# A wider row pitch in scratch memory and 2 KB packets for the loads of an embedding kernel

**Trace summary.** The page is one execution under the profiler, slowest core; times in us unless marked ns, Lnnn a source line. Parts: engine busy times, 40 slices in busy tenths (PEclk is TensorE's granted clock), DMA queues, the critical chain, the costliest instruction groups (busy, mean ns, idle before and its releaser), DMA issues.

```text
span 739.1 us, 8517 instructions
## 1 busy us (share of the span) xinstructions
PE 688.7 (93%) x2276; PEld 432.3 (58%) x2276; DVE 611.9 (83%) x421; ACT 415.8 (56%) x548; POOL 602.0 (81%) x378
## 2 busy tenths in 40 slices
PE   0448889999999999999999999999999999999998
PEld 0114556666666666666666666666666666666664
DVE  1239869999999999999999999999999999997860
ACT  0205636566666556656666656756666655665442
POOL 5526699899999999999999999999999997666550
PEclk9977989999999999999999999999999999999999
DMA  5898999999999999888889888888889988744200
GB/s 141 184 194 179 216 207 231 212 203 210 206 207 207 207 217 199 192 199 192 197 196 216 198 197 186 194 183 202 192 192 210 210 197 196 172 103 97 58 0 1
DMA packets 78462, 133.04 MB, mean 180 GB/s; under 512 B 42526, under 2 KB 45854, under 8 KB 70382
## 3 DMA queue, kind: packets, MB, share of 16 engines
q1 hardware_dynamic: 67632, 127.40, 77.3%
q0 software_dynamic: 5120, 2.63, 2.2%
q10 hardware_dynamic: 5694, 2.83, 1.5%
HBM read 95.07 MB, written 4.20 MB: 134 GB/s over the span
## 4 chain that ended last, share of the span: by engine, by line
PE 87%; POOL 5%; DMA 5%; issue 2%; ACT 0%; ACTq 0%; SPq 0%; POOLq 0%
PE acc L448 38%; PE acc L453 16%; PE acc L454 15%; PE acc L455 15%; POOL rows L416 3%; DMA fields<-rows 3%; POOL zl L404 2%; DMA rows<-table_dram,idx 2%; PE acc L736 1%; DMA idx_base<-idx_base_dram 1%; PE xr L731 0%; PE xr L728 0%; PE acc L743 0%; PE zv L731 0%; PE zv L728 0%
## 5 line engine op out<-in xcount | busy, mean ns | idle before, releaser
L404 POOL TENSOR_TENSOR zl<-z,zh 128x1024 fp32r<-128x1024 f32 x186 | 443.2, 2391 | 49.2 <-ACT zh L316 45.5
L448 PE MATMUL acc<-z,raw 128*128 128x512 f32 (+1 forms) x728 | 349.7, 602 | 42.0 <-DVE z L373 42.0
L373 DVE TENSOR_TENSOR z<-xr,h 128x2048 f32<-128x2048 f32 (+1 forms) x160 | 297.4, 1860 | 35.6 <-ACT xr L299 19.2
L316 ACT ACTIVATE zh<-z 128x1024 fp32r<-128x1024 f32 x186 | 196.8, 1058 | 141.8 <-DVE z L373 99.4
L448 PEld LDWEIGHTS acc<-z,raw 128*128 128x128 f32 (+1 forms) x728 | 140.2, 193 | 148.0 <-issue 116.8
L453 PE MATMUL acc<-zh,w1h 128*128 128x512 f32 x384 | 204.1, 532 | 5.6 <-POOL zl L404 5.6
L373 DVE TENSOR_TENSOR z<-xr,r 120x2048 f32<-120x2048 f32 x64 | 126.4, 2015 | 40.8 <-DMA r<-fields 35.9
L454 PE MATMUL acc<-zh,w1l 128*128 128x512 f32 x384 | 152.9, 398 | 0.0
L455 PE MATMUL acc<-zl,w1h 128*128 128x512 f32 x384 | 152.8, 398 | 0.0
L416 POOL DMA_INDIRECT rows<-table_dram,idx_slot x130 | 124.9, 961 | 24.2 <-issue 21.4
L453 PEld LDWEIGHTS acc<-zh,w1h 128*128 128x128 f32 x384 | 73.1, 190 | 50.8 <-issue 28.7
(11 more groups left out here) (38 smaller groups left out, 220.0 us busy)
## 6 DMA issues: line engine op xcount, KB each, us to landing
x<-fields SPq DMA_DIRECT2D x32, 1280.0 KB, 8.6
h<-hd SPq DMA_DIRECT2D x128, 256.0 KB, 6.1
r<-fields SPq DMA_DIRECT2D x32, 768.0 KB
s<-fields SPq DMA_DIRECT2D x64, 192.0 KB
r<-fields SPq DMA_DIRECT2D x32, 192.0 KB
s<-fields SPq DMA_DIRECT2D x64, 48.0 KB
fields<-rows SPq DMA_DIRECT2D x27, 80.0 KB
rows<-table_dram,idx_slot POOLq DMA_INDIRECT x130
```

Of the source, the lines that this page charges most:

```text
L316: act.activation(zh[0:p, at, :, :], source, ACT.Copy).then_inc(high_done, 1)
L373: dve.tensor_tensor(to, x, other, ALU.mult).then_inc(mul_done, 1)
L404: pool.tensor_tensor(zl[0:p, at, :, :], z[0:p, z_slot(k, first):z_slot(k, first) + 2, :], zh[0:p, at, :, :].bitcast(f32), ALU.subtract).th ...
L448: mm = pe.matmul(acc, raw[:, place * S0:(place + 1) * S0], z[0:p, z_slot(k, b), :], start=start, stop=stop)
```

**Old kernel.**

| | before |
|---|---|
| median time, us | 739.09 (738.39 to 739.93) |
| the profiled execution: time / span, us | 740.94 / 739.1 |
| TensorE busy | 688.7 us (93%) |
| VectorE busy | 611.9 us (83%) |
| GpSimd busy | 602.0 us (81%) |
| ScalarE busy | 415.8 us (56%) |
| DMA packets, MB, mean rate | 78462, 133.04 MB, 180 GB/s |
| packets under 512 B / under 2 KB / under 8 KB | 42526 / 45854 / 70382 |

**Reference program.**

```python
e = stack([tbl_f[ids[:, f]] for f in range(40)], axis=1)            # 512 x 40 x 32
h0 = relu(einsum('bid,bjd,ijs->bsd', x, x, W0) + b0)                # 128 outputs per (b, d)
next_hidden, direct0 = h0[:, :64], h0[:, 64:]
direct1 = relu(einsum('bid,bjd,ijs->bsd', x, next_hidden, W1) + b1)
z = sum(concatenate([direct0, direct1], axis=1), axis=-1)           # 512 x 192
h = concatenate([z, dense_ctx], axis=1)
y = relu(relu(h @ W_top1 + b_top1) @ W_top2 + b_top2) @ W_top3
```

**Change tried.** Each row of the scratch memory now starts 17 x 2 KB = 34 KB after the one before it, and only the first 2 KB are used. A store is eight transfers, one for each group of 8 field rows. The pair rows `r0` are loaded in eight transfers of 2 KB packets in place of two of 8 KB packets, and the fields `x1` in five of 2 KB packets in place of one of 10 KB packets. The waits count accordingly.

```diff
+PITCH = 17 * COLS
...
-    fields = nc.dram_tensor("fields", [CHUNKS * EXT, COLS], f32, kind="Internal").ap()
+    fields = nc.dram_tensor("fields", [CHUNKS * EXT, PITCH], f32, kind="Internal").ap()
...
         def store_fields(sp, cit, q):
-            chunk = scratch(fields, cit, q, EXT).rearrange("f (b d) -> (f b) d", d=D)
+            chunk = scratch(fields, cit, q, EXT)[:, 0:COLS].rearrange("(g f) (b d) -> f b g d", f=FG, d=D)
             sp.wait_ge(gathered[q], 16 * GATHERS * (cit + 1))
-            sp.dma_start(chunk[0:F * CB, :].rearrange("(g p) d -> p g d", p=128),
-                         rows[:, q, :].rearrange("p (g d) -> p g d", d=D)).then_inc(stored[q], 16)
-            sp.dma_start(chunk[F * CB:EXT * CB, :].rearrange("(g p) d -> p g d", p=128),
-                         rows[:, q, 0:WRAP * CB // 128 * D].rearrange("p (g d) -> p g d", d=D)).then_inc(stored[q], 16)
+            for g in range(EXT // FG):
+                at = g % GATHERS
+                sp.dma_start(chunk[:, :, g, :], rows[:, q, at * D:(at + 1) * D]).then_inc(stored[q], 16)
...
             for first, n in PARTS0:
-                windows = bass.AP(tensor=chunk.tensor, offset=chunk.offset + (4 + first) * COLS,
-                                  ap=[[COLS, n], [STRIDE * COLS, BLOCKS], [1, 4 * COLS]])
-                sp.dma_start(r0[first * BLOCKS:(first + n) * BLOCKS, q, :, :].rearrange("p r n -> p (r n)"),
-                             windows).then_inc(r0_loaded[q], 16)
+                for r in range(4):
+                    windows = bass.AP(tensor=chunk.tensor, offset=chunk.offset + (4 + r + first) * PITCH,
+                                      ap=[[PITCH, n], [STRIDE * PITCH, BLOCKS], [1, COLS]])
+                    sp.dma_start(r0[first * BLOCKS:(first + n) * BLOCKS, q, r, :], windows).then_inc(r0_loaded[q], 16)
...
-            sp.dma_start(x1[:, q, :], chunk[0:F, :].rearrange("(u a) n -> u (a n)", a=XA)
-                         .unsqueeze(0).broadcast_to([HV, XU, XA * COLS])).then_inc(x1_loaded[q], 16)
+            for a in range(XA):
+                sp.dma_start(x1[:, q, a * COLS:(a + 1) * COLS], chunk[a:F:XA, 0:COLS]
+                             .unsqueeze(0).broadcast_to([HV, XU, COLS])).then_inc(x1_loaded[q], 16)
```

More of the change, by code:

```diff
@@ L291, in copy_x @@
             elif s["n"] == 0:
-                act.wait_ge(x1_loaded[q], 16 * (cit + 1))
+                act.wait_ge(x1_loaded[q], 16 * XA * (cit + 1))
             last = before(it, x_users, k)
@@ L342, in multiply @@
                 else:
-                    dve.wait_ge(r0_loaded[q], 32 * (cit + 1))
+                    dve.wait_ge(r0_loaded[q], 32 * 4 * (cit + 1))
             if s["products"][0][0] == kind:
@@ L408, in take_indices @@
             pool = nc.gpsimd
-            need(pool, stored[q], 32 * cit)
+            need(pool, stored[q], 16 * (EXT // FG) * cit)
             col = (cit * 2 + q) * GATHERS
@@ L470, in load_s0 @@
             for first, n in PARTS0:
-                at = chunk[4 - 4 * s + first:4 - 4 * s + first + n, :]
+                at = chunk[4 - 4 * s + first:4 - 4 * s + first + n, 0:COLS]
                 nc.sync.dma_start(s0[first * BLOCKS:(first + n) * BLOCKS, q, s * COLS:(s + 1) * COLS],
@@ L480, in load_layer0 @@
                 sp.wait_ge(mul_done, count("product", bit, (c * STEPS + 6, "S")))
-            sp.wait_ge(stored[q], 32 * (cit + 1))
+            sp.wait_ge(stored[q], 16 * (EXT // FG) * (cit + 1))
             chunk = scratch(fields, cit, q, EXT)
```

**Outcome.** New time over old: 1.0032, so close to no change.

The changed kernel takes 742.0 us (median of 13 runs, 738.59 to 744.95) against 739.62 us of the kernel before (13 runs, 738.39 to 741.64): a ratio of 1.0032, 95% interval 1.002 to 1.0045. It is slower by 0.3%. The profiled execution took 742.0 us, with a span of 740.1 us.

What follows compares the result with a forecast made beforehand. TensorE was taken to bound the full pipeline, with 0 us change there; at the start -7 + 3 + 1.5 = -2.5 us, and perhaps 1 us more from a faster field load, gave 735.5 us, range 727 to 746.

Steps and rivals of the forecast that it cites:

- That TensorE bounds the full pipeline: Full pipeline: TensorE is busy all 40 us from 400 to 440 us, and the change takes nothing from it.
- That the longer issuing costs nothing in the full pipeline: Full pipeline: some 9 us more SyncE issuing per chunk, 1 to 4 us late, falls on buffers needed later: 0 us.
- That stores and gathers of the start get faster among 2 KB packets: First 100 us: the store gets back about 5 us and the gathers 2 us, together -7 us.
- That rows farther apart would help the transfers: First 100 us: rows lying farther apart, together with 2 KB packets, speed stores and gathers; no separate size given.
- That eight-part stores cost about 1.5 us each on two stores of the start: Start's chain: issuing a store in eight parts adds about 1.5 us on each of two stores, +3 us.
- The way named for the other side: Third to sixth chunk: SyncE's issues and the queue's filling delay two loads each by some 4 us, giving 745 us.

**Why the prediction was wrong.**

The main cause of the measured outcome: the change leaves SyncE, which issues the DMAs, no spare time, and so the time won at the start is lost again. A round of its issues for one chunk lasts 20.82 us on average (20.19 to 21.60 us, 24 rounds), where TensorE's chunk lasts 20.64 us. From 109 to 609 us it never pauses for more than 0.37 us between two issues, where before its pauses came to 262.1 us. When ScalarE issued the eight transfers of a store in place of SyncE (with its loop unrolled for that), the kernel took 730.5 us in place of 742.0; when the stores stayed with SyncE and each took 1.2 us less to issue (rows 2 KB apart), it took 732.3 us.

**That TensorE bounds the full pipeline** was right of the kernel before. It stopped being the only bound when SyncE's round became longer than TensorE's, 20.82 us against 20.64.

**That the longer issuing costs nothing in the full pipeline** was the step that failed. The prediction counted 9 us of additional issues per chunk, saw 5.6 us free before the next field load, and held that the rest would fall on transfers with time to spare. Three things were wrong in it.

The first is the size. Between 400 and 520 us SyncE's issues went from 45.5 to 118.0 us; with 5.8 chunks in 120 us, that is 12.5 us more per chunk. The pair rows' eight took 5.28 us, as counted, but a store's took 4.93 us where 4.1 was counted (0.9 and six of 0.53), since an issue with 34 KB rows takes 0.62 us where one with 2 KB rows takes 0.47; and the fields' five took 3.16 us where 2.75 was counted. These three make 10.6 us. The other 1.9 us lie in issues that had not been touched, such as the first `s0` pair, from 1.4 us to mostly 1.8 to 2.9 us.

The second is the reasoning by slack. Double buffers forgive being late once. A queue whose round is longer than the period is later each time, and in the end any buffer is used up. The prediction should have compared the whole round with the whole period. SyncE was busy 7.8 us per chunk before (45.5 us in 5.8 chunks), so 12.8 of 20.6 us were free and not only the 5.6 us that it looked at. Its own 9 us would have fitted into them. The 12.5 us that were measured did not, with the 0.4 us of short gaps between issues added.

The third is that eight loads of constants stand in SyncE's order at 105 us, for 4.2 us. Before, they even took 12.4 us to issue, from 97.6 us on, but SyncE had free time, and the fourth chunk was not late (20.56 us). Now they pushed all that followed back, the store that GpSimd waits for among it, and the fourth chunk took 26.25 us in place of 20.56. With these loads behind the last chunk it took 21.82 us, and the median was 738.8 us.

**That stores and gathers of the start get faster among 2 KB packets** was right in direction, and too small. The prediction gave it 7 us. With the loads alone in 2 KB packets, stores and pitch as before, the second chunk ended 16.9 us earlier, at 94.82 and not 111.69 us, and the kernel took 724.2 us. GpSimd's wait for the fourth store fell from 14.84 to 4.66 us: from the store's first issue to the gather behind it went 6.5 us in place of 15.3, and from the last gather before the store to the store 6.0 us in place of 10.7. That is 8.8 us where 5 was given for the store and 4.6 us where 2 was given for the gathers. Sixteen empty issues per chunk between the old large transfers brought 4.1 us by the second chunk and left that wait at 13.85 us. So spacing whole loads apart is the smaller part. It is not shown whether the smaller packets or the spreading of each load over four or five times as many transfers brought the rest, since the two came together. The Trainium skill, page "DMA: Bandwidth & Descriptors", section "Queues, rings and completion order", says that each DMA engine takes turns between its queues, a whole packet at a time. A packet there is a group of typically 9 to 17 descriptors, single pieces of a transfer, and not one of the 2 KB or 8 KB entries that the profile calls packets. If the groups hold as many pieces as before, smaller pieces make each turn shorter, and a store on ScalarE's queue waits less. The shorter wait agrees with it, but no run here shows the turns themselves. Nor do the runs tell which of the two loads counts for more.

**That rows farther apart would help the transfers** was not borne out. With the stores on ScalarE, so that SyncE has time, the kernel took 729.05 us with rows 2 KB apart and 730.5 us with rows 34 KB apart.

**That eight-part stores cost about 1.5 us each on two stores of the start** had the right sign and was too small. That made 3 us. Between the loads alone and the loads with eight-part stores, both with rows 2 KB apart, the second chunk ended 4.8 us later (99.65 against 94.82 us), and the fourth took 23.18 us in place of 20.55. The whole difference is 8.0 us (732.3 against 724.2). Most of it is not SyncE's time: with all the split stores issued by ScalarE the second chunk ended at 100.44 us, and the kernel took 729.05 us, still 4.8 us more than with the loads alone.

**The way named for the other side**, SyncE's issuing as slow as the transfers, was the one that came true, in part. It had been placed in the third to sixth chunk, with some 8 us and 745 us in all. The fourth chunk did lose 5.7 us, but 3.5 us more went in chunks 11 to 24 in the profiled execution, in the full pipeline where nothing was to be lost. What held these chunks up was SyncE's lack of time; that the queue's filling had a part in it is not shown.

The Trainium skill, page "Trainium Kernel Development and Optimization", section "Key Constraints", says that issuing DMAs from several engines only saves the sequencer's issue time. The runs agree with it: moving the stores to ScalarE left the bytes and packets as they were and took eight issues of 0.62 us per chunk from SyncE, and here that was worth 11.5 us. They do not show that nothing else was saved, since the stores changed queues with it.

**What to carry to other kernels.**

Before splitting transfers, add up the issuing engine's own time for a whole round, free time included, and compare it with the period of the pipeline; an engine that the profile's table of busy times leaves out, as it does SyncE, can still become the slowest. Splitting is worth pricing part by part: here the split loads brought 15.2 us, while the split stores and the pitch together cost 17.8 us. And a one-time piece of work that stands in a queue's order (here 4.2 us of loads of constants) is free only as long as that queue has free time.

**What the runs showed of the hardware.**

Where nothing held it up, an issue of a DMA on SyncE took between 0.32 us (4 bytes) and about 0.65 us (a pair row load of 48 or 192 KB), and the form of the address counted more than the bytes: the same 16 KB store part took 0.47 us to issue with rows 2 KB apart and 0.62 us with rows 34 KB apart.

Issues can also be held up for much longer. h1's four took mostly 2.6 us in the kernel before and 2.8 to 4.3 us in the changed one. Single issues took 6.88 us (a field load at 77 us) and 5.55 us (a load of constants at 97.6 us) in the kernel before, and in the kernel with empty issues one store issue at 74 us took 4.79 us. What held them up was not isolated.

The same bytes took less of the DMA engines' time in smaller packets: SyncE's queue took 77.3% of the span before (127.40 MB) and 70.3% with the loads alone in 2 KB packets (127.42 MB, in a span 16.8 us shorter).

A short stall of TensorE cost more than its length here: after 3.92 us of waiting its matmuls started 0.43 us apart for about 2.5 us, where they had started 0.23 us apart before. The granted clock was 0.50 from 135.7 to 138.2 us, the lower of the clock's two levels, 1.2 in place of 2.4 GHz. By an estimate that is some 1.2 us (half of 2.5 us) of the 5.7 us that the fourth chunk lost.
